# A fused four-layer gated cross-attention and FFN kernel: the three softmax attention stages rebuilt in tiles, buffers and order

**Profile.** One profiled execution on the slowest core, in us unless ns is written; L12 is line 12 of the kernel. 1 busy time (PEld: TensorE's weight loads), 2 busy tenths in 40 slices (PEclk: granted clock), 3 DMA queues, 4 the chain that ended last, 5 costly groups with the idle time before them and its releaser, 6 DMA issues. The chain is left out here.

```text
span 982.8 us, 17720 instructions
## 1 busy us (share of the span) xinstructions
PE 665.6 (68%) x5019; PEld 523.0 (53%) x5019; DVE 612.2 (62%) x1955; ACT 388.6 (40%) x1052; POOL 328.5 (33%) x317
## 2 busy tenths in 40 slices
PE   2788883148999817887159735888429999883460
PEld 1566662126777616776138634777406777453450
DVE  3699986858888484444345665555354666477564
ACT  1555542625665202232132112455307776360340
POOL 3344442022332106777110103777413322100251
PEclk9899986559999758999667656999858999995595
DMA  4000000832221101112442000111230000000015
GB/s 134 28 17 21 17 6 1 302 100 68 76 75 38 44 1 38 51 51 50 100 147 69 19 25 22 48 48 51 36 95 23 22 21 12 22 22 1 17 33 134
DMA packets 46737, 51.18 MB, mean 52 GB/s; under 512 B 6048, under 2 KB 38816, under 8 KB 46048
## 3 DMA queue, kind: packets, MB, share of 16 engines
q1 hardware_dynamic: 40320, 38.20, 13.0%
q0 software_dynamic: 5504, 11.28, 4.7%
q10 hardware_dynamic: 864, 1.10, 0.3%
HBM read 39.02 MB, written 11.53 MB: 51 GB/s over the span
## 5 line engine op out<-in xcount | busy, mean ns | idle before, releaser
L1299 POOL DMA_INDIRECT xg<-XN,idx_t x92 | 91.6, 995 | 190.5 <-DVE idx_t L1314 156.7
L313 POOL TENSOR_TENSOR kexp<-kT,consts 128x1024 f32<-128x1024 f32 x48 | 94.5, 1970 | 152.5 <-ACT kT L346 147.9
L1392 PE MATMUL PT<-w,probs 128*128 128x128 f32 x640 | 90.2, 285 | 19.6 <-DVE w L1327 8.5
L1400 PE MATMUL S<-xgT,w 128*128 128x128 f32 x688 | 97.9, 288 | 2.1 <-ACT xgT L1361 2.1
L448 PE MATMUL S<-kexp,qT 128*128 128x512 f32 x192 | 96.8, 629 | 0.0
L234 DVE TENSOR_REDUCE rowmax<-S 128x8 f32<-128x512 f32 x96 | 65.9, 686 | 48.2 <-PE S L448 47.0
L1392 PEld LDWEIGHTS PT<-w,probs 128*128 128x128 f32 x640 | 78.7, 194 | 27.8 <-issue 21.5
L1303 POOL DMA_INDIRECT YS<-ys,goal_t x80 | 82.9, 1036 | 29.2 <-issue 20.8
L496 PEld LDWEIGHTS PT<-vexp,PTs 128*64 128x64 f32 x1536 | 85.0, 140 | 13.9 <-ACT PTs L362 7.9
L1400 PEld LDWEIGHTS S<-xgT,w 128*128 128x128 f32 x688 | 89.8, 204 | 4.2 <-ACT xgT L1361 4.2
L496 PE MATMUL PT<-vexp,PTs 128*64 128x18 f32 x1536 | 89.8, 214 | 2.4 <-ACT PTs L362 1.6
(11 more groups left out here) (298 smaller groups left out, 1368.4 us busy)
## 6 DMA issues: line engine op xcount, KB each, us to landing
ctx_t<-in_ctxT SPq DMA_DIRECT2D x48, 128.0 KB, 2.1
WA<-in_moe SPq DMA_DIRECT2D x1, 4096.0 KB, 14.8
WB<-in_moe SPq DMA_DIRECT2D x16, 256.0 KB, 2.8
WA<-in_moe SPq DMA_DIRECT2D x4, 1024.0 KB, 7.4
probs<-YS SPq DMA_DIRECT2D x6, 512.0 KB, 5.3
kexp<-YS SPq DMA_DIRECT2D x6, 512.0 KB, 6.2
YS<-xg SPq DMA_DIRECT2D x1, 2048.0 KB, 23.0
XN<-probs SPq DMA_DIRECT2D x6, 256.0 KB, 2.4
```

The lines of the kernel that those rows point to most:

```text
L313: nc.gpsimd.tensor_tensor(m.kexp[q][:], m.kT[q][:].unsqueeze(1).to_broadcast([P, HALF, P]), m.head_mask.unsqueeze(2).to_broadcast([P, HALF ...
L1299: nc.gpsimd.indirect_dma_start(m.xg[q][:], None, m.XN, bass.IndirectOffsetOnAxis(ap=m.idx_t[q][:], axis=0))\
L1392: out = nc.tensor.matmul(Y[p][:, 0:D], hT[p][:, k * P:(k + 1) * P], m.w2[p][:, k * D:(k + 1) * D], start=(k == 0), stop=(k == FC - 1))
L1400: out = nc.tensor.matmul(H_[q][:, k * P:(k + 1) * P], m.w1[q][:, k * P:(k + 1) * P], m.xgT[q][:], start=True, stop=True)
```

**Starting point.**

| what | value |
|---|---|
| median of the timed runs | 980.01 us |
| span of the profiled execution | 982.8 us |
| its own time | 982.92 us (the slowest of the three runs) |
| attention of layer 0 | about 24 to 155 us of the span |
| attention of layer 1, its statistics | about 213 to 331, 331 to 337 us |
| attention of layer 3, its statistics | about 725 to 845, then to 850 us |
| TensorE, VectorE, ScalarE, GpSimd busy | 68%, 62%, 40%, 33% |
| TensorE busy in 70 us of layer 0 / 56 of layer 1 / 85 of layer 3 | 58.77 / 55.84 / 84.53 us |
| VectorE busy in the same | 63.16 / 47.68 / 51.19 us |
| one tile in the steady state (start of one score matmul to the next) | 7.67 us in layer 0, about 6.4 in layer 1, about 6.0 in layer 3 |

**Reference program.**

```python
# layer 0
Qn = layernorm(Q, g_pre, b_pre); Kn = layernorm(K, g_pre, b_pre)
q, k, v = heads(Qn @ Wq.T), heads(Kn @ Wk.T), heads(V @ Wv.T)
L = jnp.clip(jnp.einsum('bqhd,bkhd->bhqk', q, k) / sqrt(128), -10000.0, 10000.0)
O = jnp.einsum('bhqk,bkhd->bqhd', softmax(L), v).reshape(B, LQ, 128)
O = layernorm(O, g_ln, b_ln)
O = O + gelu(O @ Wo.T)
# layers 1 and 3 (3: no mask, biases on q, k, v)
scores = jnp.einsum('bhqd,bhkd->bhqk', Q, K) / sqrt(8)
scores = jnp.where(mask[:, None, :, :] == 0, NEG, scores)
out = jnp.einsum('bhqk,bhkd->bhqd', softmax(scores), V)
out = out @ W_o.T + b_o
# every layer
x = x + tanh(g) * out
```

**Change tried.** In the three attentions:

- The scores of a tile come from four matmuls, each on a 64x64 part of the array (head half by sequence), and not from two on the full array. q is copied without zeros in one instruction.
- In layer 1 the mask is loaded once, turned into a bf16 table of 0 and -2^100, and added to the scores in PSUM by two bf16 matmuls with the identity; the predicated copy on VectorE is gone.
- Maximum, subtraction, exponential and (layers 1 and 3) the copy of the turned probabilities act on 1024 columns at once.
- The weighing alternates the two sequences from one matmul to the next; the values' projection is written as four matmuls with 64 output rows each.
- The output bias is no longer a matmul: GpSimd adds the gated bias to x. In layers 1 and 3 GpSimd also normalizes the input (ScalarE did). In layer 0 it normalizes the output (VectorE did), and gain and offset are applied in ScalarE's copy.
- ctx transposed is loaded once at the start (1 MB) and not per tile; layer 2 uses the same copy.
- The row statistics are made inside the attention in three groups of tiles; batch_stats is gone.
- The steps are written out without the hardware loop, in a new order on each engine, with deeper buffers (qkv is projected three tiles ahead, vexp has four buffers).

```diff
+    steps = range(-5, T + lag)
+    there = lambda u: 0 <= u < T
+    mx = lambda u: m.rowmax[u % 2]
...
+            if L1:
+                sp.dma_start(m.mask[:], m.mask_dram).then_inc(s.mask_in, 16)
+            if fetch is not None:
+                for t in range(T):
+                    fetch(sp, t)
...
+            def find_max(u):
+                if not there(u):
                     return
...
+                sc = m.S[u % 2][:].rearrange("p (h k) -> p h k", k=S)
+                upto(dve, s.scores_done, u)
+                nc.vector.tensor_reduce(mx(u)[:], sc, AX_X, ALU.max).then_inc(s.max_done, 1)
+                upto(dve, s.max_done, u)
+                if L0:
+                    nc.vector.tensor_scalar(mx(u)[:], mx(u)[:], -clip, clip, ALU.max, ALU.min).then_inc(s.clipped, 1)
+
+            def subtract_max(u):
+                if not there(u):
+                    return
+                sc = m.S[u % 2][:].rearrange("p (h k) -> p h k", k=S)
+                pr = m.probs[u % 2][:].rearrange("p (h k) -> p h k", k=S)
+                rows = mx(u)[:].unsqueeze(2).to_broadcast([P, H, S])
+                upto(dve, s.pt_done, u - 2, 2)
+                if L0:
+                    upto(dve, s.clipped, u)
+                    nc.vector.scalar_tensor_tensor(pr, sc, -clip, rows, ALU.max, ALU.subtract).then_inc(s.sub_done, 1)
+                else:
+                    nc.vector.tensor_tensor(pr, sc, rows, ALU.subtract).then_inc(s.sub_done, 1)
+
...
+                upto(dve, s.out_done, w)
+                upto(dve, s.biased, w)
+                xt = m.x[:, w, :]
+                nc.vector.scalar_tensor_tensor(xt, m.PT[:, F:F + D], tg, xt, ALU.mult, ALU.add).then_inc(s.x_done, 1)
+                upto(dve, s.x_done, w)
+                last = nc.vector.bn_stats(m.bn6[:, w, :], xt)
+                for g, (lo, hi) in enumerate(GROUPS_OF_STATS):
+                    if w == hi - 1:
+                        last.then_inc(s.bn_done, 1)
+                        row_stats(nc, dve, s, m.work, m.bn6, slice(lo, hi), g)
+
+            if L1:
+                dve.wait_ge(s.mask_in, 16)
+                nc.vector.tensor_scalar(m.far[:], m.mask[:], 0, FAR, ALU.is_equal, ALU.mult).then_inc(s.far_ready, 1)
+            for t in steps:
+                find_max(t + 1)
+                take_turned_probs(t)
+                subtract_max(t + 1)
+                average(t)
...
+                nc.gpsimd.tensor_tensor(m.kexp[u % 2][:], m.kT[u % 2][:].unsqueeze(1).to_broadcast([P, HALF, P]),
+                                        m.head_mask.unsqueeze(2).to_broadcast([P, HALF, P]),
+                                        ALU.mult).then_inc(s.kexp_ready, 1)
...
+                    return
+                dev, hat = m.omv[t % 2][:, 1:2], m.hat[t % 2]
+                pool.wait_ge(s.stats_done, 2 * t + 2)
+                upto(pool, s.hat_done, t - 1)
+                nc.gpsimd.tensor_scalar(m.ovar[:], dev, LN_EPS, None, ALU.add).then_inc(s.eps_added, 1)
+                upto(pool, s.eps_added, t)
+                nc.gpsimd.tensor_tensor(m.orstd[:], m.ovar[:], m.minus_half[:, 0:1], ALU.pow).then_inc(s.pow_ready, 1)
+                upto(pool, s.pow_ready, t)
+                upto(pool, s.oT_done, t - 2)
+                upto(pool, s.scaled_done, t - 2)
+                nc.gpsimd.tensor_scalar(hat[:], m.raw[t % 2][:], m.omv[t % 2][:, 0:1], m.orstd[:],
+                                        ALU.subtract, ALU.mult).then_inc(s.hat_done, 1)
+                upto(pool, s.hat_done, t)
+                upto(pool, s.ola_ready, t - 1)
+                nc.gpsimd.tensor_tensor(m.scaled[:], hat[:], m.g_ln, ALU.mult).then_inc(s.scaled_done, 1)
+                upto(pool, s.scaled_done, t)
+                nc.gpsimd.tensor_tensor(m.ola[:, t, :], m.scaled[:], m.b_ln, ALU.add).then_inc(s.ola_ready, 1)
+
...
+                upto(pool, s.xT_done, u - 2)
+                nc.gpsimd.tensor_scalar(m.xn[u % 2][:], m.x[:, u, :], m.rstd[:, u:u + 1], m.nmr[:, u:u + 1],
+                                        ALU.mult, ALU.add).then_inc(s.xn_ready, 1)
+                upto(pool, s.xn_ready, u)
+                nc.gpsimd.tensor_tensor(m.x[:, u, :], m.x[:, u, :], gated_bias, ALU.add).then_inc(s.biased, 1)
+
+            for t in steps:
+                spread_keys(t + 2)
+                normal_output(t - 1)
+                normal_input(t + 5)
+            if not L0:
+                for g, (lo, hi) in enumerate(GROUPS_OF_STATS):
+                    pool.wait_ge(s.var_ready, g + 1)
+                    nc.gpsimd.tensor_tensor(m.rstd[:, lo:hi], m.work.base[:, lo:hi], m.minus_half[:, lo:hi],
...
+                act.wait_ge(s.pt_done, 2 * t + 2)
+                upto(act, s.pv_done, t - 1)
+                nc.scalar.copy(m.PTs[:], m.PT[:]).then_inc(s.pt_out, 2)
...
+                    if L0:
+                        nc.scalar.activation(m.oT[:], A[:, 0:P], ACT.Identity, scale=m.g_ln_col, bias=m.b_ln_col)\
+                            .then_inc(s.oT_ready, 1)
...
+                upto(act, s.sub_done, u)
+                pr = m.probs[u % 2][:]
+                nc.scalar.activation(pr, pr, ACT.Exp, scale=scale).then_inc(s.exp_done, 1)
...
+                upto(act, s.v_done, u)
+                upto(act, s.scores_done, u - 2)
+                upto(act, s.kexp_ready, u - 2)
+                nc.scalar.activation(m.kT[u % 2][:], QKV[:, P:2 * P], ACT.Identity, bias=bk)
+                nc.scalar.activation(m.qT[u % 2][:], QKV[:, 0:P], ACT.Identity, bias=bq).then_inc(s.k_out, 1)
+                upto(act, s.pv_done, u - 4)
+                for hh in range(2):
...
+                    take_qkv(t + 3)
+                    exponential(t + 1)
+                else:
+                    exponential(t + 1)
+                    take_qkv(t + 3)
...
+            def score(u):
+                if not there(u):
+                    return
+                q = u % 2
+                upto(pe, s.sub_done, u - 2)
+                if L1:
+                    far = m.far[:, u * S:(u + 1) * S].unsqueeze(1).to_broadcast([P, HALF, S])
+                    for h in range(2):
+                        nc.tensor.matmul(m.S[q][:, h * F:(h + 1) * F], m.ident16[:], far, start=True, stop=False)
+                upto(pe, s.kexp_ready, u)
+                for h in range(2):
+                    half = slice(64 * h, 64 * h + 64)
                     for b in range(2):
...
+                        rows = slice(64 * b, 64 * b + 64)
+                        out = nc.tensor.matmul(m.S[q][rows, h * F:(h + 1) * F], m.qT[q][half, rows],
+                                               m.kexp[q][half, :, rows], start=not L1, stop=True)
+                out.then_inc(s.scores_done, 1)
...
-            def weigh(t, p):
...
+                upto(pe, s.xnT_ready, u)
+                upto(pe, s.k_out, u - 1)
+                upto(pe, s.v_out, u - 1)
+                nc.tensor.matmul(QKV[:, 0:P], wq, m.xnT[u % 2][:], start=True, stop=True)
+                keys = m.cnT[u % 2][:] if L0 else m.ctxT[:, u * P:(u + 1) * P]
+                nc.tensor.matmul(QKV[:, P:2 * P], wk, keys, start=True, stop=True).then_inc(s.qk_done, 1)
+                for b in range(2):
+                    for hh in range(2):
+                        out = nc.tensor.matmul(QKV[64 * hh:64 * hh + 64, (2 + b) * P:(3 + b) * P],
+                                               m.ctxT[:, u * P + b * S:u * P + (b + 1) * S], wv, start=True, stop=True)
+                out.then_inc(s.v_done, 1)
...
                 upto(pe, s.v_out, t)
...
+                for cc in range(CH):
+                    if cc % 4 == 0:
+                        pe.wait_ge(s.pt_out, 2 * t + 1 + cc // 4)
+                    for b in range(2):
+                        turned = m.PTs[:, cc * P + 64 * b:cc * P + 64 * b + 64]
+                        out = nc.tensor.matmul(m.PT[64 * b:64 * b + 64, cc * VW:(cc + 1) * VW], turned,
+                                               m.vexp[t % 4][:, b, cc * VW:(cc + 1) * VW], start=True, stop=True)
                 out.then_inc(s.pv_done, 1)
...
+                nc.tensor.matmul(m.PT[:, F:F + D], m.oT[:], wo, start=True, stop=True).then_inc(s.out_done, 1)
...
+            if L1:
+                pe.wait_ge(s.far_ready, 1)
+            for t in steps:
+                score(t + 1)
+                turn_probs(t)
+                turn_rows(t)
+                project(t + 3)
+                weigh(t)
+                project_output(t - lag)
+            if not L0:
+                upto(pe, s.x_done, T - 1)
+                warm_up(nc, m, 2)
...
                 sp.dma_start(m.ctx[:], a["ctx"].rearrange("(t p) d -> p t d", p=P)).then_inc(s.ctx_in, 16)
...
                 sp.dma_start(m.kraw[:], a["kernel0"]).then_inc(s.small_in, 16)
```

More of the change, by code:

```diff
@@ L27 @@
 LN_EPS = 1e-5
-NEG = -1000000000.0
+FAR = -2.0 ** 100
 SELU_SCALE = 1.0507009873554804934193349852946
@@ L155, in row_offsets, with attention @@
```

(123 more changed lines are left out.)

287 lines of the change are left out of this document (72 added, 215 removed).

**Predicted.** It took TensorE's instruction stream to bound layers 1 and 3 and VectorE layer 0. Savings of 19 + 19 + 30 + 6 - 5 = 69 us gave 911 us, between 875 and 955.

**Outcome.** Change in run time: -7.4%.

The changed kernel takes a median of 911.66 us over four runs (908.81 to 913.17), the kernel before 981.46 us beside it: ratio 0.9265, 95% interval 0.9237 to 0.9292.

The account below looks back on a forecast made before the run.

Parts of the forecast that it names:

- waits between the engines take back a part: Attention tiles: waits eat part of the gain; the chain from turned probabilities back to PT lies near 4.5 us.
- VectorE alone decides layer 0: Layer 0 steady state: VectorE sets the pace, busy 63.16 of 70 us, at 7.67 us per tile.
- TensorE sets the pace in layers 1 and 3: Steady state of layers 1 and 3: TensorE is busy practically throughout, so its instruction stream sets the pace.
- Scores and weighing of 1.1 us each: TensorE, per tile: overlapping array parts cut scores from 1.88 and weighing from 1.83 to 1.1 us each.
- The rival: Fp32 passes block, four-tile scores take 3.4 us, GpSimd paces layer 0: about 1000 us; slower given 0.06.
- 4.8 forecast: Layer 3 attention: 4.8 us per tile after the change, from about 6.0.
- 5.2 forecast: Layer 1 attention: 5.2 us per tile after the change, from about 6.4.
- 19 each were forecast: Layers 1 and 3: the shorter tiles save 19 us in each layer.
- Layer 0 saves 30 us: Layer 0: VectorE loses 1.53 us of normalization and some 0.4 of small instructions; 5.8 us per tile, 30 less.
- GpSimd's longer chain: Layer 0, part of the rival: three to four more dependent steps make GpSimd the new pace.
- The separate statistics save 3 us per layer: Behind layers 1 and 3: the separate statistics save about 3 us each.
- The whole ctx and the whole mask cost 5 us: Whole ctx at the start and whole mask in layer 1: together cost about 5 us.

**Why the prediction was right, and which terms were off.**

The main cause: in its attentions this kernel was held by TensorE's instruction stream, in layer 0 by VectorE just above it, and the change shortens that stream by letting parts of the array work at once. With full-array scores and the weighing done sequence by sequence, and the rest of the change kept, the kernel took 973.92 us against 911.66. Of these 62 us, 52 stand in the three stretches with scores, 17.2 to 17.3 in each; 3.8 stand before layer 1's scores, where that kernel loads a mask twice as large, and 8.7 in stretches that the packings hardly touch, less 2.2 at the start. So the two packings are worth 52 of the 79 us by which these stretches became shorter, and of the other 27, 22 are layer 0's. The forecast of 911 us rested on the packings and had most parts in nearly the right sizes, but two of its steps did not happen as told: that waits between the engines take back a part, and that VectorE alone decides layer 0.

- TensorE sets the pace in layers 1 and 3: right. With the weighing alone put back to one sequence after the other, it became 0.69 us longer and the tile by the same 0.69 us in both layers. Nothing of it was hidden, and the kernel took 946.37 us; 25.5 of these 35 us stand in the stretches with scores, 5.5 behind them at the end, where the mean granted clock was 0.72 and not 0.75.
- Scores and weighing of 1.1 us each, from an overlap seen in layer 2's small matmuls: right, they take 1.02 and 1.04 us per tile, from 1.72 and 1.77. The rival, that the two passes of one fp32 matmul block those behind them and the scores take 3.4 us, did not happen: eight passes, which end to end would take 3.4 us at the 0.43 us that one takes on the full array (1.72 us for four), start and finish within about 1.02 us. With the bias matmul (0.41 us) gone as well, layer 3's tile fell from 6.30 to 4.81 us (4.8 forecast), and layer 1's from 6.39 to 5.24 (5.2 forecast), 0.43 above layer 3: its two mask matmuls. The stretches with scores became 19.7 (layer 1) and 20.2 us (layer 3) shorter, where 19 each were forecast.
- Waits between the engines eat a part of the gain: this did not happen. In layer 3 scores, weighing and bias matmul give 0.69 + 0.73 + 0.41 = 1.83 us, the tile fell by 1.49. What took back the difference is TensorE's own: the projections of keys and values, the latter now four matmuls, take 0.29 us more (0.96 against 0.67), the change of the array's layout about 0.15; a gap of 0.09 us before the weighing went. In the steady state of the layer one tile has a wait (1.04 us for ScalarE's exponential), the others none. The 4.8 us of layer 3 came out by two errors that cancel: the tile before was taken at 6.0 us where it was 6.30, and about 0.65 us was taken off the gain for waits where 0.34 was lost.
- Changing the array from 128x128 to 64x64 and back costs about 0.15 us per tile: the full-array scores took 0.70 us more but the tile only 0.55. The Trainium skill's page TensorEngine Tiling (Array Packing), section Key Properties, says that changing the tiling mode drains the engine. The trace agrees in that the step into the scores is 0.10 us longer and the turning behind them 0.06; that a drain makes these, no row shows.
- Layer 0 saves 30 us, by VectorE losing 1.53 us of normalization and some 0.4 us of small steps: half the mechanism, and too small. It went from 7.7 to 5.11 us per tile (5.8 was forecast), 39 us less from its first scores to its last. VectorE's normalization of the output counted as 1.53 us of work; it is 0.34 us of work and a wait behind GpSimd's spreading of the keys. Moved to GpSimd in the kernel before (with the loop written out), it brought 1.1 us per tile (964.18 us in all), and left TensorE as the pace at 6.58. With all of the change but the packings the tile took 6.17 us, TensorE busy without a gap (55.00 of 55 us) and VectorE 77%; the packings took it from there to 5.11, where TensorE is busy 95% and VectorE 94%. The forecast took VectorE's saving off the tile as if VectorE stayed the only limit; without the packings its 5.8 us could not have been reached. GpSimd's longer chain, which it feared as the new pace, fits in the tile (GpSimd is busy 85%).
- The separate statistics save 3 us per layer: about right, 3.0 and 2.4. From the last statistics of a row to the next stage's first work on VectorE it is 3.6 us after and 6.6 (layer 1) and 6.0 (layer 3) before.
- The whole ctx and the whole mask cost 5 us: the term was mis-sized, it is 10.3. The first scores of layer 0 come 4.7 us later, those of layer 1 5.7 us later against the last of layer 0. With the mask loaded during the FFN before, 4.8 us of these came back and the kernel took 904.08 us. The start of layer 0 was not tried; the 1 MB of ctx transposed stands there in the queue ahead of small loads, and TensorE's first work, which waits for one of them (gate_b), comes at 20.5 us and not at 16.5:

```profile
16.53 6.43 PE L117 MATMUL S<-wts,consts 128*128 128x512 f32 x8 [16.53 <-DMA gate_b<-in_gate_b]
20.52 5.50 PE L95 MATMUL S<-wts,consts 128*128 128x512 f32 x8 [20.52 <-DMA gate_b<-in_gate_b]
```

The first line is the kernel before, the second the changed one.

The two misses of the sum, 9 us too little saved in layer 0 and 5 us too little lost at the stage starts, pull against each other: the nearness of 911 to 911.66 is partly luck.

The order of the steps has a part that only shows when the packing is there. With the alternation put alone into the kernel before, the time fell by 12 us only, while in the changed kernel the same alternation is worth 35 (in the stretches with scores 11.9 against 25.5): in layer 1 TensorE then idled 0.51 us per tile before the weighing, waiting for ScalarE's copy of the turned probabilities. The change puts the projections into that place, and there the trace shows no idle time. How the rest of the new order, the deeper buffers and the merged steps share what is left was not taken apart. Over all these traces the part of the span behind layer 3's last scores, which the edits hardly touch, lay between 149 us (mean granted clock 0.77) and 156 us (0.72), and the part from layer 1's last scores to layer 3's first between 415 and 424. So totals are sure to some 5 to 10 us only, while the paces of layers 1 and 3 repeat to 0.02 us per tile.

**What to carry to other kernels.**

When one engine's row in a steady stretch equals its length, price a change by the starts of that engine's instructions, not by their durations; and look for small matmuls elsewhere in the same trace that show whether the array overlaps. When an engine that holds a stage is relieved, look which engine comes next and at what pace: here TensorE stood at 6.2 to 6.6 us per tile just below VectorE's 7.7. Compare two runs stretch by stretch, as a total also holds stretches that the edit doesn't touch. A shortened stream only pays where something stands between a producer and the copy it waits for: check which work covers each hand-over before counting the gain. Where an instruction of one shape is several times longer in most of its occurrences than in a few, suspect a wait inside it; find what ran beside it on the other engines before sizing its removal.
